# SAGE stages of a graph network: VectorE evicts one bank in four of the fetch products, ScalarE the other three

### Which function is being tuned?

```python
# graph: 12500 nodes, 200000 edges, 128 features
def _sage_conv(x, src, dst, Wl, Wr, b):
    msg = x[src]
    agg = jax.ops.segment_sum(msg, dst, num_segments=n)
    cnt = jax.ops.segment_sum(jnp.ones((src.shape[0],), x.dtype), dst, num_segments=n)
    agg = agg / jnp.maximum(cnt, 1.0)[:, None]
    return agg @ Wl.T + x @ Wr.T + b
...
# x = _layernorm(x + GAT layers(x))          a graph attention part comes first
h = _sage_conv(x, src, dst, Wl0, Wr0, b0)
h = jax.nn.relu(_bn_eval(h, g0, be0, rm0, rv0))
h = _sage_conv(h, src, dst, Wl1, Wr1, b1)
h = _bn_eval(h, g1, be1, rm1, rv1)
x = _layernorm(x + h, axis=-1)
```

### What was edited?

`evict` of every fourth group (3, 7, 11, 15) moves from ScalarE to VectorE, with a semaphore of its own, `evd`; TensorE waits for the one or the other. VectorE's step gets a new order: the four evictions are put between `sources`, `turned`, `centre`/`scale` and `combine`, `targets` moves from the first place to the last, and `sources` moves ahead of `turned`.

```diff
--- before.py
+++ after.py
@@ -429,7 +429,7 @@
                       "var", "std", "norm", "own_b")
         n_fin = phase_sems("n_f0", norm_plain, ("xsb", "mps", "msb", "stored"))
         lst = phase_sems("ls", ("in", "read", "oh", "lt", "lts", "nps", "lt2", "pos", "ohp", "rhs", "sc", "ev", "tp", "ix", "out"))
-        hyb = phase_sems("h", ("ohs", "ohd", "gps", "ev", "seg", "comb", "var", "std", "norm", "own"),
+        hyb = phase_sems("h", ("evd", "ohs", "ohd", "gps", "ev", "seg", "comb", "var", "std", "norm", "own"),
                          ("turn", "at", "ht", "mps", "used"))
         h_in = {k: [sem(f"h_{k}_in{u}") for u in range(2)] for k in ("lists", "idx", "own", "rows")}
         h_out = [sem(f"h_out{u}") for u in range(2)]
@@ -1141,7 +1141,7 @@
             def step(e, t):
                 gather, node = there(e, t), there(e, t - 2)
                 for g in range(GP):
-                    if gather:
+                    if gather and g % 4 < 3:
                         evict(e, t, g)
                     if node and g == 7:
                         own_copy(e, t - 2)
@@ -1360,12 +1360,19 @@
                 eng.matmul(psc[0:NP_, 1, D:2 * D], ones[0:1, 0:NP_], brow_s[:, layer, :], start=False, stop=True
                            ).then_inc(hyb["mps"], 1)
 
+            def emptied(e, k, g):
+                k, g = (k - 1, g + GP) if g < 0 else (k, g)
+                if g % 4 == 3:
+                    eng.wait_ge(hyb["evd"], (e + n0) * 4 + (k * 4 + g // 4 + 1))
+                else:
+                    eng.wait_ge(hyb["ev"], (e + n0) * 12 + (k * 12 + g // 4 * 3 + g % 4 + 1))
+
             def gather(e, k, g):
                 u, n = k % 2, e + n0
                 if g == 0:
                     eng.wait_ge(hyb["ohs"], n + (k + 1))
                 if g >= 4 or there(e, k - 1):
-                    eng.wait_ge(hyb["ev"], n * GP + (k * GP + g - 3))
+                    emptied(e, k, g - 4)
                 for q in range(4):
                     last = eng.matmul(psa[q * SLOTS:(q + 1) * SLOTS, g % 4, 0:D3],
                                       oh_src[u][:, g, q * SLOTS:(q + 1) * SLOTS], table1[:, 4 * g + q, :],
@@ -1380,7 +1387,7 @@
                         eng.wait_ge(hyb["comb"], n + (k - 1))
                         eng.sem_inc(alone, 1)
                 if g < GP:
-                    eng.wait_ge(hyb["ev"], n * GP + (k * GP + g + 1))
+                    emptied(e, k, g)
                 if g == GP:
                     eng.wait_ge(h_in["rows"][u], n * (8 * TP) + 16 * TP * (k // 2 + 1))
                 rows_g = h_rows[:, g, :] if g < GP else h_prow[u][:, g - GP, :]
@@ -1902,19 +1909,31 @@
                 eng.sem_inc(hyb["norm"], 1)
                 link.end()
 
+            def evict(e, k, g):
+                eng.wait_ge(hyb["gps"], (e + n0) * GP + (k * GP + g + 1))
+                eng.tensor_copy(h_rows[:, g, :], psa[:, g % 4, 0:D3]).then_inc(hyb["evd"], 1)
+
             def step(e, t):
                 if there(e, t):
-                    targets(e, t)
+                    evict(e, t, 3)
+                if there(e, t + 1):
+                    sources(e, t + 1)
+                if there(e, t):
+                    evict(e, t, 7)
                 if there(e, t - 2):
                     turned(e, t - 2)
-                if there(e, t + 1):
-                    sources(e, t + 1)
+                if there(e, t):
+                    evict(e, t, 11)
                 if there(e, t - 2):
                     centre(e, t - 2)
                     if layer:
                         scale(e, t - 2)
+                if there(e, t):
+                    evict(e, t, 15)
                 if there(e, t - 1):
                     combine(e, t - 1)
+                if there(e, t):
+                    targets(e, t)
             sources(0, 0)
             return step
```

### Where does the old version spend its time?

How to read it: one execution, slowest core, us unless ns; L and a number is a source line. 1 busy time by engine, 2 the same in 40 slices (tenths; PEclk the granted TensorE clock), 3 DMA queues, 4 the chain that set the end, 5 groups by cost and what they waited for, 6 DMA issues and landing times.

```text
span 10018.1 us, 186968 instructions
## 1 busy us (share of the span) xinstructions
PE 5788.4 (58%) x45410; PEld 4112.5 (41%) x45411; DVE 4894.9 (49%) x14591; ACT 3134.8 (31%) x7548; POOL 5135.9 (51%) x4758
## 2 busy tenths in 40 slices
PE   2355555555555592444444444445667888488887
PEld 2243433434444362444444444444434444244444
DVE  5344444444444513555545545554555555355555
ACT  0011111010111002444434434443145555255555
POOL 1365655646564003555555555550266666477776
PEclk9866666665666555555555555555589898799999
DMA  3322222222222423222222212221234444344444
GB/s 89 33 44 57 44 53 48 44 57 44 57 44 60 130 90 24 37 37 38 38 37 38 38 36 37 38 37 27 71 97 111 111 111 111 90 110 108 110 108 100
DMA packets 734638, 649.38 MB, mean 65 GB/s; under 512 B 455873, under 2 KB 627486, under 8 KB 734233
## 3 DMA queue, kind: packets, MB, share of 16 engines
q0 software_dynamic: 194624, 386.92, 18.3%
q1 hardware_dynamic: 468324, 238.10, 9.3%
q10 hardware_dynamic: 71640, 23.81, 0.9%
HBM read 564.73 MB, written 83.23 MB: 65 GB/s over the span
## 4 chain that ended last, share of the span: by engine, by line
PE 24%; issue 23%; another core or an unknown queue 18%; DVE 14%; DVEq 6%; ACT 6%; DMA 5%; SPq 3%; ACTq 1%; POOL 1%; POOLq 0%
PE psa L1370 7%; PE psc L1387 5%; PE psa L1296 2%; PE psa L1526 2%; PE psc L1257 2%; SPq L863 2%; ACT acc L1124 2%; DVEq L550 1%; ACT oht L1025 1%; DMA t_gat<-acc 1%; ACT ohb L1022 1%; DVEq L553 1%; DMA t_part<-den 1%; PE psa L1527 1%
## 5 line engine op out<-in xcount | busy, mean ns | idle before, releaser
L573 POOL DMA_INDIRECT rows<-t_gat,idx x3200 | 3166.4, 989 | 2787.9 <-PE psa L1296 1073.4
L594 POOL DMA_INDIRECT acc<-t_part,acc x1400 | 1798.4, 1285 | 813.6 <-issue 581.0
L1296 PE MATMUL psa<-rhs,rows 128*128 128x176 f32 (+1 forms) x6400 | 1746.3, 427 | 180.0 <-issue 144.2
L1124 ACT ACTIVATE acc<-psa 128x384 bf16<-128x384 f32 x3200 | 1344.0, 504 | 1205.1 <-PE psa L1370 702.6
L1296 PEld LDWEIGHTS psa<-rhs,rows 128*128 128x128 f32 x6400 | 1513.6, 310 | 246.4 <-issue 205.2
L1370 PE MATMUL psa<-den,rhs 125*32 125x384 bf16 x12800 | 914.6, 360 | 447.0 <-ACT acc L1124 316.8
L1025 ACT ACTIVATE oht<-psc 66x1024 bf16<-66x1024 bf16 x406 | 413.7, 1019 | 2284.6 <-remote 1874.1
L1284 PE MATMUL psc<-oh,wgt 128*8 128x22 f32 (+1 forms) x6400 | 330.7, 206 | 746.6 <-issue 510.9
L1370 PEld LDWEIGHTS psa<-den,rhs 125*32 125x32 bf16 x12800 | 298.5, 98 | 1052.7 <-ACT acc L1124 645.0
L1268 PE MATMUL psc<-adw,oht 66*128 66x17 bf16 (+1 forms) x3248 | 152.3, 173 | 940.2 <-ACT oht L1025 912.3
L1257 PE MATMUL psc<-identb,ohb 128*66 128x128 bf16 x3248 | 415.1, 300 | 356.2 <-ACT ohb L1022 193.9
(11 more groups left out here) (332 smaller groups left out, 8707.9 us busy)
## 6 DMA issues: line engine op xcount, KB each, us to landing
rows<-list_src SPq DMA_DIRECT2D x200, 500.0 KB
rows<-t_gat,idx POOLq DMA_INDIRECT x3200
acc<-y_d SPq DMA_DIRECT2D x50, 1000.0 KB, 5.0
y_d<-stg SPq DMA_DIRECT2D x100, 250.0 KB, 2.0
acc<-t_part,acc POOLq DMA_INDIRECT x1400
acc<-t_sage SPq DMA_DIRECT2D x300, 62.5 KB
adw<-win_d SPq DMA_DIRECT2D x836, 2.2 KB
adw<-win_d SPq DMA_DIRECT2D x788, 0.4 KB
```

The source lines that it names most:

```text
L573: eng.indirect_dma_start(rows[:, j, 0:spec["width"]], None, spec["table"], bass.IndirectOffsetOnAxis(ap=idx[:, j:j + 1], axis=0)).then_inc ...
L594: eng.indirect_dma_start(h_prow[u][:, t, :], None, t_parts[layer], bass.IndirectOffsetOnAxis(ap=h_idx[u][:, t:t + 1], axis=0)).then_inc(h_ ...
L1124: eng.activation(h_rows[:, g, :], psa[:, g % 4, 0:D3], ACT.Copy).then_inc(hyb["ev"], 1)
L1296: last = eng.matmul(sums(half, q, h), rows[:, half * TH + j, 0:D], right, start=(j == 2 * q), stop=(j == 2 * q + 1))
```

### How long did it take before?

| what | value |
|---|---|
| time, median of 3 runs | 10016.45 us (9995.3 to 10016.6) |
| the profiled execution: its own time | 10019.69 us |
| its span in the profile | 10018.1 us |
| TensorE (PE) busy, share of the span | 5788.4 us, 58% |
| VectorE (DVE) busy | 4894.9 us, 49% |
| ScalarE (ACT) busy | 3134.8 us, 31% |
| GpSimd (POOL) busy | 5135.9 us, 51% |
| SAGE layers, stretches of the span | about 7280 to 8560 us and 8720 to 10000 us |

### What was expected?

TensorE was taken to set the pace; a 12.9 us step, less 1.5 for evictions, plus 4.9 standstill and 2 to 2.5 clock loss, became about 18.6 us, 1130 us more over 198 steps: 11150 us, range 10700 to 11850.

### Faster or slower?

Slower: a run takes 11.0% more time than it did.

The changed kernel took 11107.67 us, the median of 8 runs (11083.99 to 11158.27); the kernel before took 10007.93 us in 8 runs beside it. The ratio is 1.1104, with a 95% interval of 1.1083 to 1.1125: 1100 us, or 11%, slower. The profiled execution has a span of 11097.7 us.

What follows compares the result with a forecast made beforehand.

Steps and rivals of the forecast that it cites:

- this mechanism and this direction: Head of TensorE's step: its first segment product waits for `combine`, then `targets`, on VectorE; slower 97%, same 1%, faster 2%.
- The size of the standstill: TensorE between steps: stands still 4.9 us, being 4.7 us for `combine` and one-hot build plus 0.2 us for two handovers.
- What the split of the evictions gives back: TensorE's waits for ScalarE to empty a bank: moving a quarter of the evictions gives back at most 1.5 us a step.
- The clock: TensorE's work behind each standstill: about 7.7 us at half clock adds some 2 to 2.5 us a step.
- its own row: Profile reading behind the clock term: after a gap of about 2 us, TensorE worked 7.7 us at 0.56, against 0.93 over the stage.
- The sum: SAGE step: 12.9 - 1.5 + 4.9 = 16.3 us, about 18.6 us with clock loss; 1130 us more over 198 steps.
- The upper figure of 11900 us: Whole kernel: about 11900 us if half clock held throughout; no clock loss at all would give 10690 us.
- The list loads: Fetched lists needed by `sources` also wait for the moved `targets`, but their load can overlap the first bank batch.
- The other side: VectorE finishes `targets` under the tail of TensorE's step, without standstill: 1.5 us a step back, about 9720 us; faster 2%.

### Why was the prediction right, and which of its terms were not?

**The main cause.** The change put VectorE's build of the one-hot matrix (`targets` of chunk t) behind `combine` of chunk t-1, at the end of VectorE's step. `combine` can't start before TensorE's last segment product of the step, and TensorE's next step begins with a segment product that needs the build. So at the head of step after step TensorE stood still, for 5.8 us on average in the second layer (291.5 us in 50 steps) and 5.5 us in the first, where it had no such wait before. With the new order alone, and all evictions left on ScalarE, the kernel took 1.1113 times the time before, as much as the whole change (1.1104). Cutting the build so that TensorE was released 1.5 us earlier took the ratio to 1.0688, and running the build twice took it to 1.1514. The dependence through `combine` is only part of it, the place at the end of VectorE's step the other: with the build moved ahead of `combine`, and so free of TensorE's last product, TensorE still waited 3.7 us a step for it. The prediction of 11150 us had this mechanism and this direction; the measured time was 11108 us.

**The size of the standstill.** It was put at 4.9 us a step: `combine` and the build, 4.7 us, and 0.2 us of handovers, an estimate with no row behind it. It was 5.8 us. The 4.7 us was right (4.8 us on average over 34 steps). Missed were 0.7 us between TensorE's end and the start of `combine`, and a handover back to TensorE that took 0.5 and 0.2 us in turn. The prediction had `combine` start as soon as TensorE ended. But VectorE came later: it was still in `scale`, which had waited for ScalarE's square root, and then had its fourth eviction. Taking the evictions off VectorE did not shorten this. There, with the new order alone, `combine` began 0.7 to 0.8 us late too, `scale` waited 0.8 us a step for ScalarE, and the whole standstill was 5.9 us.

**What the split of the evictions gives back.** "At most 1.5 us" a step was subtracted, for ScalarE's relief. TensorE's idle time ahead of its fetch products did fall, by 1.4 us a step in the second layer, from 2.07 to 0.69 (the part that ScalarE's evictions ended from 1.49 to 0.56), and by 0.8 us in the first. But the reason was wrong: with ScalarE evicting all 16 banks in the new order it fell just as far, to 0.63 us (0.46). So the fall came with the new order and its standstill, and not with the split; in the second layer this credit came near its size by luck. It fits the run with the build twice, where a longer standstill left 0.01 us. Which property of the order does it (the time for ScalarE to catch up, or the slower products behind the standstill) was not told apart.

**The clock.** It was to cost 2 to 2.5 us a step, on the ground that 7.7 us of work would run at half clock behind each standstill. This was the mis-sized term. The size did not follow from its own row either: 7.7 us at 0.56 would take about 4.6 us at 0.93 (an estimate, in proportion to the clock), so 3 us should have been added. The half-clock stretch was 4.1 to 4.4 us long in the windows read, with 0.54 over the first 4.2 us of a step on average, the kernel before had its own (0.93, not 1), and TensorE's busy time grew by 0.9 us a step in the second layer and 1.3 us in the first. That it hangs on the idle time was shown: 16 idle products in the standstill raised the granted clock of the 4.2 us behind it from 0.54 to 0.70 and took 0.5 us off TensorE's own work of a step, but the idle time ahead of the fetch products grew by 0.7 us, and the time was the same, 1.112 times that before. The Trainium skill, "TensorE: Matmul & The Clock Gate", section "What's actually happening", has the low level as the default that activity releases; the 0.50 and 0.52 behind two standstills and the 0.98 after the first of these stretches agree.

**The sum.** 12.9 - 1.5 + 4.9 + 2.3 = 18.6 us a step was forecast. Measured were 12.9 - 1.4 + 5.8 + 0.9, less 0.2 us of smaller gaps, 18.0 us, in the second layer, and 18.6 us in the first. A standstill that was sized 0.9 us too small and a clock term more than 1 us too large in that layer nearly cancelled, and this is why the total came so close: the mechanism was foreseen, the nearness of 11150 to 11108 us was luck. The upper figure of 11900 us, for half clock throughout, was given without working, and no run shows it.

**The list loads.** That they would overlap was right: `sources` waited for a list for 0.7 us in 50 steps. With the new order alone, where no eviction stands ahead of it, it waited 119.6 / 50 = 2.4 us a step, and the kernel took no longer for it (1.1113 against 1.1104).

**The other side.** The best case named, the build running under the tail of TensorE's step for 9720 us, did not occur. Running the build ahead of `combine` took 2.1 us off the wait at the step's head, yet the kernel took 1.1236 times the time before, as in the second layer TensorE's idle time ahead of the fetch products grew by 1.9 us and its busy time by 2.1 us, at a clock of 0.75. And with the build back in its first place and the four evictions left on VectorE the kernel took 1.0482 times the time before: a bank's eviction stood behind the build of 3.2 us, and TensorE waited 3.5 us a step for VectorE's evictions. What makes ScalarE idle between evictions in the middle of a step stays open.

### What carries over to other kernels?

When work moves within one engine's program order, look at what its new neighbours wait for: an operation placed behind one that needs another engine's last result, and needed by that engine's first instruction of the next step, is serial however idle its engine is on average (VectorE was 49% busy). Before giving short, urgent work such as evictions to an engine, ask how long its longest instruction is; a bank can wait that long. And a wait that shrinks after a change need not have shrunk because of the part meant to shrink it: test the parts one at a time.

### What did the runs show of the hardware?

GpSimd's issue of an indirect gather, 0.95 us by its median, takes about 3 us when it starts amid VectorE's one-hot build: 10219.05 for 2.94 us in the kernel after, ending 0.8 us behind the build's end. With the build run twice, two gathers of a step are stretched, as this timeline of that kernel shows:

```profile
10215.50 0.94 POOL L594 DMA_INDIRECT acc<-t_part,acc  x1 [0.30 <-issue]
10215.71 3.16 DVE L1853 TENSOR_TENSOR oh_dst<-iota,acc 128x2875 bf16<-128x2875 bf16 x1 [0.18 <-DVE acc L1849]
10216.74 2.94 POOL L594 DMA_INDIRECT acc<-t_part,acc  x1 [0.30 <-issue]
10218.90 3.15 DVE L1855 TENSOR_TENSOR oh_dst<-iota,acc 128x2875 bf16<-128x2875 bf16 x1
10219.98 2.89 POOL L594 DMA_INDIRECT acc<-t_part,acc  x1 [0.30 <-issue]
...
10222.58 1.54 PE L1394 MATMUL psc<-acc,oh_dst 128*125 128x384 bf16 x4 [9.15 <-DVEq L1857]
10223.18 0.95 POOL L594 DMA_INDIRECT acc<-t_part,acc  x1 [0.30 <-issue]
```

The Trainium skill, "SBUF — State Buffer", section "SBUF: two separate sides", describes a port pair that a VectorE instruction with two SBUF inputs and a GpSimd instruction that reads SBUF take from each other for a whole instruction. The build has two SBUF inputs, and these rows agree in that the gather waits, with about 2 us a build. They show no build that waits: the gather begun at 10215.50 and the one that ended at 10219.68 overlap the start of a build, and the builds took 3.16 and 3.15 us. GpSimd has room for it here: in the window of the kernel after the segment products showed no wait for its rows.

The second thing is a case of the clock falling behind partial work. With the build moved ahead of `combine`, TensorE was busy for 4.2 of 7.5 us in short bursts, at a granted 0.95, and the 7.2 us behind that ran at 0.53, though it was then busy without a gap.
